# Perceiver kernel on one core: value stores of the projection on ScalarE's queue, key weights ahead of value weights, keys ahead of everything else in layer 0's streamed attention, and pairs of chunks for head 1

## The chip, the cores and the metric

One Trainium2 chip, one core of it. The kernel is one launch; its time is device microseconds from start to end of that launch. Before the change three runs took 3214.77, 3207.35 and 3210.47 us, median 3210.47 us.

## The reference

A small latent array x (128 tokens of 256 numbers) goes through four layers. Each layer attends to a long context (12544 keys of 192 numbers), then to itself (a different attention in each layer), then through a mixture of experts. Cut to what the change touches, which is the cross attention of layers 0 to 2:

```
for layer in 0, 1, 2:
    q = layernorm(x) @ Wq[layer] (+ bq)            # 128 x 256, 16 heads of 16
    k = context @ Wk[layer] (+ bk)                 # 12544 x 256
    v = context @ Wv[layer] (+ bv)                 # 12544 x 256
    p = softmax(q k^T / 4), masked in layer 0      # per head
    x = x + (p v) @ Wo[layer]
    x = x + self_attention[layer](...)
    x = x + experts[layer](...)
```

The last layer computes its cross attention in another way that the change does not touch.

## The kernel before

All is written by hand for five engines, with explicit semaphores; each engine runs its instructions in the order of the code, and a wait holds all that stands behind it on that engine.

**Projection** (`project_context`). The context is read once and the keys and values of layers 0 to 2 are made from it together. It comes in 14 halves `i` of 896 keys (`NH`; two halves make one of 7 chunks of 1792 keys). For each half there are 6 key tiles (`key_tile(i, n)`, layer `n // 2`, 10 matmuls each) and 7 value tiles (`value_tile(i, t)`, all three layers at once, 10 matmuls each). To keep float32 precision, context and weights are split into a rounded part and a rest: ScalarE rounds (`round_context`, `round_weights`), VectorE subtracts (`low_context`, `low_weights`). A key tile then goes ScalarE `high` (L365), VectorE `key_rest` (L468), ScalarE `middle` (L370), GpSimd `low` (L516): three bf16 parts, which SyncE stores to DRAM (`store_parts`, L280, 84 stores). VectorE takes value tiles out of PSUM (`take_value`, L479), and per chunk SyncE stores one 1.9 MB piece for each layer (`store_values`, L273, 21 stores), placed by hand among the stores of key parts. In half 0 the six key tiles come first, then all value tiles; VectorE makes the query (`query`, L456 to L461) behind the second key tile, and ScalarE waits for it before it goes on to the fourth key tile.

At the start SyncE's queue loads half 0 of the context, then the weights in the order Wv of layer 0, Wk and Wv of layer 1, Wk and Wv of layer 2, then half 1. ScalarE's queue loads the mask, Wk of layer 0, Wq and the key biases. The lower 64 rows of each weight are needed twice, and one DMA reads them with a leading dimension of two copies (`[[0, 2], [D, C1], [1, D]]`). Rounding and subtracting a layer's weights waits for both Wk and Wv of it.

**Streamed cross attention** (`streamed_cross_attention`, layers 0, 1 and 2; `masked` is layer 0). Head by head and chunk by chunk: unit `v` is one chunk of one head. TensorE makes scores twice. First `top(v, w)` (L699), two windows of 896 keys a unit, whose maximum VectorE takes (L854). Then, nine units later (`LEAD`), `scores(k)` (L712) with the head's maximum subtracted by an extra row, the exponential on ScalarE (L780), and `sums` (L728) with the values. The first `scores` of a layer is issued behind 18 windows: 14 of head 0 and 4 of head 1. The keys stand stacked in 96 rows; rows 96 to 98 hold ones (`ones_rows`, L602: one DMA of 3 partitions) and row 99 the mask in layer 0 (`mask_rows`). The ring `keys` holds 3 heads. SyncE fills it with 6 DMAs for each group of chunks: head 0 in groups of 2, 2, 2 and 1 chunks (`FIRST`), all other heads in groups of 4 and 3 (`HALVES`). `top` waits for the group's six DMAs; in layers 1 and 2 the first `scores` waits for the ones (`key_rows`), in layer 0 the first `top` waits for ones, mask rows and the query rows (`stack`).

In layers 1 and 2 the program order of SyncE is: head 0's first two groups, three query rows, head 0's other two groups, the ones for all three ring places, head 1's two halves, head 2's first half. In layer 0 it is: three query rows, ones, two mask rows, one more query row, head 0's four groups (each once its key parts have landed), head 1's halves, a wait for every store of the projection, late ones and mask rows, head 2.

Of the kernel before, what the change touches and what calls it, by code (L numbers as in the profile page):

```python
# [199 lines left out]
def project_context(nc, g, a):  # L200
# [7 lines left out]
    with ExitStack() as ctx:  # L208
# [18 lines left out]
        LOADS = [16 * (4 + (2 if l else 0)) for l in range(NL)]  # L227
# [23 lines left out]
        def _(sp):  # L251
# [9 lines left out]
            def load_weights(l, which):  # L261
                cols = slice(l * D, l * D + D)
                for w, name in which:
                    sp.dma_start(w_a[:, w, cols], a[f"L{l}_xattn_{name}"][0:128, :]).then_inc(sem(f"weights{l}"), 16)
                    sp.dma_start(w_b[:, w, cols], dram(a[f"L{l}_xattn_{name}"], 128 * D, [[0, 2], [D, C1], [1, D]]))\
                      .then_inc(sem(f"weights{l}"), 16)

            def store_values(c, l):
                sp.wait_ge(sem("values"), TPC * (c + 1))
                dst = dram(g.values, l * g.layer_values + c * 128 * H * TPC * VW,  # L270
                           [[H * TPC * VW, 128], [1, H * TPC * VW]])
                src = values[c % 2][:, l * H:l * H + H, :, :].rearrange("p h t e -> p (h t e)")
                sp.dma_start(dst, src).then_inc(written(f"values_out{c % 2}"), 16)  # L273
# [16 lines left out]
            for i in range(NH - 2):  # L290
                for n in range(NK2):
# [3 lines left out]
                    if i >= 2 and n == 3 + i % 2:  # L295
                        store_values(i // 2 - 1, i % 2)
                    if i >= 2 and i % 2 == 1 and n == 1:
                        store_values(i // 2 - 1, 2)
            for n in range(2 * NK2):
                store_parts((NH - 2) * NK2 + n)  # L300
                if n in (0, 2, 4):
                    store_values(NCH - 2, n // 2)
                if n in (7, 8, 9):
                    store_values(NCH - 1, n - 7)

        @block.tensor
        def _(pe):
# [24 lines left out]
            for n in range(NK2):  # L332
                pe.wait_ge(sem("weight_parts"), 2 * (n // DG + 1))
# [10 lines left out]
            pe.wait_ge(sem("drop"), 1)  # L344
            for t in range(GT):
                value_tile(0, t)
# [13 lines left out]
        def _(act):  # L360
# [20 lines left out]
            def round_weights(l):  # L381
                cols = slice(l * D, l * D + D)
                act.wait_ge(sem(f"weights{l}"), LOADS[l])
                act.copy(wh_a[:, :, cols], w_a[:, :, cols]).then_inc(sem("weights_rounded"), 1)
                act.copy(wh_b[:, :, cols], w_b[:, :, cols]).then_inc(sem("weights_rounded"), 1)

            act.dma_start(mask8[:], a["mask"].rearrange("(p n) -> p n", p=128)).then_inc(sem("mask"), 16)
            act.dma_start(w_a[:, 0, 0:D], a["L0_xattn_Wk"][0:128, :]).then_inc(sem("weights0"), 16)
            act.dma_start(w_b[:, 0, 0:D], dram(a["L0_xattn_Wk"], 128 * D, [[0, 2], [D, C1], [1, D]]))\
               .then_inc(sem("weights0"), 16)  # L390
            act.dma_start(wq, a["L0_xattn_Wq"].rearrange("(k p) n -> p k n", p=128)).then_inc(sem("wq"), 16)
            for l in range(1, NL):
                for k in range(DG):
                    act.dma_start(bk[:, l, k:k + 1], dram(a[f"L{l}_xattn_bk"], 128 * k, [[1, 128], [1, 1]]))\
                       .then_inc(sem(f"weights{l}"), 16)
            round_context(0)
            round_weights(0)
            act.wait_ge(sem("bk_zero"), 1)
            for n in range(NK2):
# [3 lines left out]
                if n < NL - 1:  # L403
                    round_weights(n + 1)
                if n == 2:
# [2647 lines left out]
```

## Time and profile before

| | |
|---|---|
| runs | 3214.77, 3207.35, 3210.47 us |
| profiled execution | 3214.21 us, of which the span from first to last instruction is 3212.5 us |
| granted clock of TensorE, mean | 0.918 |
| busy: PE, PEld, DVE, ACT, POOL | 90%, 75%, 57%, 42%, 13% |
| projection | from 3.9 to about 394 us |
| streamed attention of layers 0, 1, 2 | from 395.5, 891.7 and 1383.2 us |

PE is TensorE, PEld its weight loads, DVE VectorE, ACT ScalarE, POOL GpSimd; SPq and ACTq are the queues of SyncE and ScalarE that issue DMAs. The profile names instructions by line of the kernel before. With PE busy for 90% of the span, the time that a change can win lies in the stretches in which PE stands idle, and whoever released PE there is the thing to look at.

### The profile page before, as it was taken

The page shows a single profiled execution, that of the slowest core. Times are in us where ns is not written, and L with a number is a line of the kernel's source. Part 1 is how long each engine was busy: PE and PEld are TensorE (multiplying, and loading weights), DVE is VectorE, ACT ScalarE, POOL GpSimd, SP SyncE. Part 2 cuts the span into 40 slices and gives each one's busy share as a digit, 9 for nine tenths or more (in the row PEclk, how much of TensorE's full clock was granted, in tenths as well). Part 3 has the DMA queues.
Part 4 walks back from the last instruction along what each step waited for, and adds up shares of the span by engine and source line. Part 5 has one row for each costly group of instructions (what it writes and reads, how often), then busy time and mean ns, then how long its engine had stood idle before and what let it go on. Part 6 is the DMA issues. An engine that isn't in the chain of part 4 may idle for free. (4 is left out here: it accounts for less than half of the span.)

```text
span 3212.5 us, 66703 instructions
## 1 busy us (share of the span) xinstructions
PE 2876.2 (90%) x27158; PEld 2422.9 (75%) x27158; DVE 1841.8 (57%) x3247; ACT 1339.7 (42%) x2195; POOL 403.1 (13%) x571
## 2 busy tenths in 40 slices
PE   6999769995969995769996869999999999999968
PEld 6999737773937774637775747999999999999857
DVE  5666468864368873458883515555555555555433
ACT  3555337770127772227773202434344343443311
POOL 2444300001000000000000004020201112000000
PEclk9999879997979997779997958999999999999879
DMA  5788796742777650576750642010101010000016
GB/s 159 292 324 307 311 221 178 191 108 97 250 166 192 177 135 30 179 175 185 182 159 21 215 94 81 1 41 1 41 1 41 1 41 1 1 1 1 17 69 222
DMA packets 192366, 394.01 MB, mean 123 GB/s; under 512 B 29724, under 2 KB 161181, under 8 KB 180730
## 3 DMA queue, kind: packets, MB, share of 16 engines
q1 hardware_dynamic: 183211, 385.44, 39.9%
q10 hardware_dynamic: 8850, 4.28, 0.5%
q8 instruction: 219, 3.59, 0.5%
q14 instruction: 86, 0.70, 0.1%
HBM read 290.13 MB, written 99.52 MB: 121 GB/s over the span
## 5 line engine op out<-in xcount | busy, mean ns | idle before, releaser
L854 DVE TENSOR_REDUCE L_xattn_tops<-psum 128x1 f32<-128x896 f32 x672 | 704.2, 1084 | 195.7 <-PE psum L699 193.8
L780 ACT ACTIVATE L_xattn_probs<-psum 128x512 f32<-128x512 f32 x1176 | 612.3, 600 | 363.6 <-PE psum L712 361.3
L1853 DVE TENSOR_SCALAR_CACHE_REDUCE L_units_raw<-psum 128x448 f32<-128x448 f32 x448 | 277.7, 620 | 460.6 <-PE psum L1769 457.7
L1813 ACT ACTIVATE L_units_raw<-L_units_raw,L_units_negmax 128x896 f32<-128x896 f32 x224 | 221.7, 1037 | 591.7 <-DVE L_units_negmax L1863 591.7
L699 PE MATMUL psum<-L_xattn_keys,L_xattn_q_stack 96*128 96x448 bf16 (+1 forms) x1344 | 387.4, 372 | 83.0 <-DMA L_xattn_keys<-key_parts 57.1
L1789 PE MATMUL psum<-wide_tokens,L_units_high 128*128 128x386 f32 x1568 | 456.2, 359 | 1.4 <-DVE L_units_low L1872 1.4
L712 PEld LDWEIGHTS psum<-L_xattn_q_stack,L_xattn_keys 99*128 99x128 bf16 (+1 forms) x4704 | 306.9, 98 | 166.6 <-issue 73.8
L712 PE MATMUL psum<-L_xattn_q_stack,L_xattn_keys 99*128 99x128 bf16 (+1 forms) x4704 | 404.1, 221 | 4.4 <-POOL L_xattn_q_stack L826 2.2
L1790 PE MATMUL psum<-wide_tokens,L_units_low 128*128 128x194 f32 x1568 | 394.8, 252 | 0.0
L728 PE MATMUL psum<-L_xattn_probs,L_xattn_values 128*17 128x128 f32 x9408 | 331.9, 276 | 2.2 <-issue 1.9
L1789 PEld LDWEIGHTS psum<-wide_tokens,L_units_high 128*128 128x128 f32 x1568 | 294.5, 188 | 11.0 <-DVE L_units_low L1872 1.6
L1790 PEld LDWEIGHTS psum<-wide_tokens,L_units_low 128*128 128x128 f32 x1568 | 299.1, 191 | 0.0
L728 PEld LDWEIGHTS psum<-L_xattn_probs,L_xattn_values 128*17 128x17 f32 x9408 | 234.5, 98 | 81.2 <-ACT L_xattn_probs L780 48.7
L1872 DVE TENSOR_TENSOR L_units_low<-psum,L_units_high 128x896 fp32r<-128x896 f32 x224 | 243.5, 1087 | 2.9 <-ACT L_units_high L1821 2.9
L1821 ACT CAST L_units_high<-psum 128x896 fp32r<-128x896 f32 x224 | 192.4, 911 | 75.4 <-PE psum L1777 75.4
L699 PEld LDWEIGHTS psum<-L_xattn_keys,L_xattn_q_stack 96*128 96x128 bf16 (+1 forms) x1344 | 104.3, 100 | 122.2 <-issue 64.8
L1777 PE MATMUL psum<-band,L_units_raw 128*128 128x128 f32 x1568 | 190.1, 272 | 2.0 <-ACT L_units_raw L1813 2.0
L516 POOL TENSOR_TENSOR proj_parts<-proj_rest,proj_parts 128x896 bf16<-128x896 f32 x84 | 160.0, 1904 | 226.9 <-ACT proj_parts L370 226.9
L1765 PE MATMUL psum<-wide_high_a,wide_q_high 128*128 128x448 f32 x448 | 173.5, 387 | 2.4 <-PEq L82 2.4
L1777 PEld LDWEIGHTS psum<-band,L_units_raw 128*128 128x128 f32 x1568 | 172.9, 140 | 2.5 <-ACT L_units_raw L1813 2.5
L2734 PE MATMUL psum<-xnT,L_ffn_w 128*128 128x128 f32 x1056 | 143.3, 294 | 28.6 <-DMA L_ffn_w<-in_L_ffn_W 12.2
L2734 PEld LDWEIGHTS psum<-xnT,L_ffn_w 128*128 128x128 f32 x1056 | 138.8, 208 | 37.2 <-issue 15.3
(442 smaller groups left out, 3982.6 us busy)
## 6 DMA issues: line engine op xcount, KB each, us to landing
L_xattn_keys<-key_parts SPq DMA_DIRECT2D x270, 224.0 KB, 4.4
key_parts<-proj_parts SPq DMA_DIRECT2D x84, 672.0 KB, 4.1
L_xattn_keys<-key_parts SPq DMA_DIRECT2D x270, 168.0 KB, 3.6
values_scratch<-proj_values SPq DMA_DIRECT2D x21, 1904.0 KB, 7.6
L_ffn_w<-in_L_ffn_W SPq DMA_DIRECT2D x32, 1024.0 KB, 7.2
L_xattn_values<-values_scratch SPq DMA_DIRECT2D x45, 476.0 KB, 6.7
L_ffn_w<-in_L_ffn_w SPq DMA_DIRECT2D x16, 1024.0 KB, 5.6
L_xattn_values<-values_scratch SPq DMA_DIRECT2D x45, 357.0 KB, 4.9
```

What stands on the lines that cost most here:

```text
L699: last = pe.matmul(top_slot(n)[:, s, :], q_stack[0:P1, h, :], keys[0:P1, v % RING, key:key + WIN // 2], start=True, stop=True)
L712: last = pe.matmul(score_bank(k)[:, i * 128:i * 128 + 128], keys[0:P2, u % RING, key:key + 128], q_stack[0:P2, u // NCH, :], start=True, s ...
L728: last = pe.matmul(sum_bank[row:row + VW, :], values[:, (h * NCH + t // TPC) % RING, t % TPC, :], probs[:, at:at + 128], start=(t < 4), st ...
L780: act.activation(group_probs(k), score_bank(k), ACT.Exp).then_inc(sem("probs"), 1)
L854: dve.tensor_reduce(tops[:, h % 2, 2 * c + w:2 * c + w + 1], top_slot(n), AX.XY, ALU.max)\
L1777: last = pe.transpose(turned_banks(gr)[:, t * 128:t * 128 + 128], raw[u % 2][:, key:key + 128], g.ident)
L1789: pe.matmul(out, high[gr][:, cols], rhs, start=(tile == 0), stop=False, skip_group_check=True)
L1790: last = pe.matmul(out[:, 0:C + 2], low[gr][:, cols], rhs[:, 0:C + 2], start=False, stop=(tile == TPC - 1), skip_group_check=True)
L1813: act.activation(half, half, ACT.Exp, bias=new).then_inc(sem("probs"), 1)
L1853: dve.tensor_scalar(raw[u % 2][:, s * SUB:s * SUB + width], bank(g, s % 2, 0, width), 0.0, None, ALU.add, ALU.max, accum_out=tops[:, h, s: ...
L1872: dve.tensor_tensor(low[gr][:], turned_banks(gr), high[gr][:], ALU.subtract).then_inc(sem("low"), 1)
L2734: last = pe.matmul(bank(g, 2 * slot + half, j * T, j * T + T), buf[par][:, k, col:col + 128], g.xnT[:, k, :], start=(k == 0), stop=(k == D ...
```

## The change

There are four edits. (1) Weights: Wk of all layers is loaded first, as one DMA of 128 rows and two DMAs of 64 rows each, Wq and the biases move to SyncE's queue behind them, then Wv. Rounding and subtracting is split: key weights layer by layer, value weights of all layers in one go; VectorE's `low_context(1)` moves behind the sixth key tile, ScalarE's `round_context(1)` behind the fifth. (2) The 21 value stores move from SyncE's queue to ScalarE's, at three places of a half that `STORES` lists. (3) In layer 0's streamed attention SyncE begins with head 0's keys; query rows, two mask rows and the last query row go to ScalarE's queue, the ones behind head 0's first pair. (4) In all three streamed layers head 1 is filled in pairs too, each with its own semaphore; in layers 1 and 2 the ones go behind head 1's first pair.

```diff
+        STORES = [(2 * c + 2, n) for c in range(NCH - 1) for n in (1, 3, 5)] + [(NH - 1, n) for n in (2, 3, 4)]
...
             load(0)
-            load_weights(0, ((1, "Wv"),))
             for l in range(1, NL):
-                load_weights(l, ((0, "Wk"), (1, "Wv")))
+                load_weights(l, 0, "Wk", sem(f"key_weights{l}"))
+            sp.dma_start(wq, a["L0_xattn_Wq"].rearrange("(k p) n -> p k n", p=128)).then_inc(sem("wq"), 16)
+            for l in range(1, NL):
+                for k in range(DG):
+                    sp.dma_start(bk[:, l, k:k + 1], dram(a[f"L{l}_xattn_bk"], 128 * k, [[1, 128], [1, 1]]))\
+                      .then_inc(sem(f"key_weights{l}"), 16)
+            for l in range(NL):
+                load_weights(l, 1, "Wv", sem("value_weights"))
             load(1)
...
-                    if i >= 2 and n == 3 + i % 2:
-                        store_values(i // 2 - 1, i % 2)
-                    if i >= 2 and i % 2 == 1 and n == 1:
-                        store_values(i // 2 - 1, 2)
...
+            def round_value_weights():
+                act.wait_ge(sem("value_weights"), 16 * 3 * NL)
+                act.copy(wh_a[:, 1, :], w_a[:, 1, :]).then_inc(sem("value_weights_rounded"), 1)
+                act.copy(wh_b[:, 1, :], w_b[:, 1, :]).then_inc(sem("value_weights_rounded"), 1)
+
+            def store_values(c, l):
+                act.wait_ge(sem("values"), TPC * (c + 1))
...
+                act.dma_start(dst, src).then_inc(written(f"values_out{c % 2}"), 16)
...
                 if n == 2:
+                    round_value_weights()
                     act.wait_ge(sem("qparts"), 1)
...
-                if n == 3:
+                if n == 4:
                     round_context(1)
...
                     high(u)
                     middle(u - 1)
+                    c, l = divmod(STORES.index((i, n)), NL) if (i, n) in STORES else (0, NL)
+                    if l < NL:
+                        store_values(c, l)
...
                 if n == 3:
-                    low_context(1)
+                    low_value_weights()
+            low_context(1)
             for t in range(GT):
                 take_value(0, t)
...
     def groups(h):
-        return HALVES if h else FIRST
+        return HALVES if h > 1 else PAIRS
...
                 if masked:
-                    sp.wait_ge(g.drain.sem("query_out"), 16)
-                    for row in range(3):
-                        stack_rows(sp, row)
-                    sp.wait_ge(g.drain.sem("mask_out"), 16)
-                    ones_rows(sp, 0, 2 * NCH, sem("key_rows"))
-                    for p in range(2):
-                        mask_rows(sp, p * NCH, sem("mask_rows"))
...
-                    for c, n in groups(0):
+                    for c, n in PAIRS:
                         for r in range(DG):
                             sp.wait_ge(g.drain.sem(f"parts_out{r}"), 16 * 2 * (c + n))
                         fill_keys(0, c, n)
+                        if c == 0:
+                            ones_rows(sp, 0, 2 * NCH, sem("key_rows"))
+                    for c, n in PAIRS:
+                        fill_keys(1, c, n)
+                    drained(sp)
...
                 else:
...
-                    for c, n in groups(0)[2:]:
+                    for c, n in PAIRS[2:]:
                         fill_keys(0, c, n)
-                    ones_rows(sp, 0, RING, sem("key_rows"))
+                    for c, n in PAIRS:
+                        fill_keys(1, c, n)
+                        if c == 0:
+                            ones_rows(sp, 0, RING, sem("key_rows"))
...
                     act.wait_ge(g.drain.sem("query_out"), 16)
+                    for row in range(3):
+                        stack_rows(act, row)
...
+                if masked:
+                    act.wait_ge(g.drain.sem("mask_out"), 16)
+                    for p in range(2):
+                        mask_rows(act, p * NCH, sem("mask_rows"))
...
+                    drained(act)
                 act.wait_ge(sem("stack"), STACK)
```

SyncE's queue at the start of layer 1's streamed attention (layer 2 reads the same); 16x3584 is one DMA of a pair of chunks, 16x7168 one of a half of four. Before:

```order
L630 DMA L_xattn_keys<-key_parts 16x3584 x12
L599 DMA L_xattn_q_stack<-query_parts 16x16x128 x3
L630 DMA L_xattn_keys<-key_parts 16x3584 x6
L630 DMA L_xattn_keys<-key_parts 16x1792 x6
L602 DMA L_xattn_keys<-ones_row 3x21x1792
L630 DMA L_xattn_keys<-key_parts 16x7168 x6
L630 DMA L_xattn_keys<-key_parts 16x5376 x6
L630 DMA L_xattn_keys<-key_parts 16x7168 x6
```

And with the change:

```order
L645 DMA L_xattn_keys<-key_parts 16x3584 x12
L614 DMA L_xattn_q_stack<-query_parts 16x16x128 x3
L645 DMA L_xattn_keys<-key_parts 16x3584 x6
L645 DMA L_xattn_keys<-key_parts 16x1792 x6
L645 DMA L_xattn_keys<-key_parts 16x3584 x6
L617 DMA L_xattn_keys<-ones_row 3x21x1792
L645 DMA L_xattn_keys<-key_parts 16x3584 x12
L645 DMA L_xattn_keys<-key_parts 16x1792 x6
L645 DMA L_xattn_keys<-key_parts 16x7168 x6
```

Head 1's first pair has moved ahead of the ones; its other chunks stay behind them.

ScalarE in half 0 of the projection, from the rounding of layer 2's weights (`proj_wh`) to that of the next half of the context (`proj_high_a`, `proj_both_b`). Before:

```order
L384 CAST proj_wh_a<-proj_w_a 128x2x256
L385 CAST proj_wh_b<-proj_w_b 128x2x256
L365 ACTIVATE proj_parts<-psum,proj_bk 128x896
L370 CAST proj_parts<-proj_rest 128x896
L407 DMA query_parts<-proj_values 128x6x128
L365 ACTIVATE proj_parts<-psum,proj_bk 128x896
L370 CAST proj_parts<-proj_rest 128x896
L376 ACTIVATE proj_high_a,proj_sums<-proj_raw_a 128x896
L378 ACTIVATE proj_both_b,proj_sums<-proj_raw_b 128x896
```

And with the change:

```order
L378 CAST proj_wh_a<-proj_w_a 128x256
L379 CAST proj_wh_b<-proj_w_b 128x256
L359 ACTIVATE proj_parts<-psum,proj_bk 128x896
L364 CAST proj_parts<-proj_rest 128x896
L383 CAST proj_wh_a<-proj_w_a 128x768
L384 CAST proj_wh_b<-proj_w_b 128x768
L410 DMA query_parts<-proj_values 128x6x128
L359 ACTIVATE proj_parts<-psum,proj_bk 128x896
L364 CAST proj_parts<-proj_rest 128x896
L359 ACTIVATE proj_parts<-psum,proj_bk 128x896
L364 CAST proj_parts<-proj_rest 128x896
L370 ACTIVATE proj_high_a,proj_sums<-proj_raw_a 128x896
```

The casts of a layer's weights are half as wide, the value weights come as two wide casts ahead of the query's store, and the second context is rounded one key tile later.

SyncE's queue at the start of layer 0's streamed attention. Before:

```order
L599 DMA L_xattn_q_stack<-query_parts 16x16x128 x3
L602 DMA L_xattn_keys<-ones_row 3x14x1792
L606 DMA L_xattn_keys<-mask_row 1x12544 x2
L641 DMA L_xattn_q_stack<-ones_bf 1x16x128
L630 DMA L_xattn_keys<-key_parts 16x3584 x18
L630 DMA L_xattn_keys<-key_parts 16x1792 x6
```

And with the change:

```order
L645 DMA L_xattn_keys<-key_parts 16x3584 x6
L617 DMA L_xattn_keys<-ones_row 3x14x1792
L645 DMA L_xattn_keys<-key_parts 16x3584 x12
L645 DMA L_xattn_keys<-key_parts 16x1792 x6
L645 DMA L_xattn_keys<-key_parts 16x3584 x18
L645 DMA L_xattn_keys<-key_parts 16x1792 x6
```

Query and mask rows have left this queue for ScalarE's, and the first pair of keys stands in front of the ones.

## Rows read from the trace of the kernel before

**Rows 1.** Windows: PE, PEld, DVE, ACT, POOL busy (count), PEclk, DMA share, GB/s.
```profile
100.00:300.00 200.00, 199.54 (x1048) 188.28 (x1047) 122.66 (x122) 104.57 (x129) 91.92 (x49) 1.00 0.87 322
395.00:423.00 28.00, 0.00 (x0) 0.00 (x0) 0.25 (x2) 0.00 (x0) 2.05 (x3) 0.50 0.98 280
```

**Rows 2.** Timeline, start of layer 1's streamed attention: start, us, engine, line, idle before.
```profile
905.88 1.65 PE L699 MATMUL psum<-L_xattn_keys,L_xattn_q_stack 96*128 96x448 bf16 x4 [8.80 <-DMA L_xattn_q_stack<-query_parts]
...
913.87 11.26 SPq L630 DMA_DIRECT2D L_xattn_keys<-key_parts  x18
...
930.10 1.68 PE L699 MATMUL psum<-L_xattn_keys,L_xattn_q_stack 96*128 96x448 bf16 x4 [9.50 <-DMA L_xattn_keys<-key_parts]
...
934.02 1.06 PE L712 MATMUL psum<-L_xattn_q_stack,L_xattn_keys 99*128 99x128 bf16 x8
```

**Rows 3.** Timeline, start of layer 2's streamed attention.
```profile
1397.46 1.65 PE L699 MATMUL psum<-L_xattn_keys,L_xattn_q_stack 96*128 96x448 bf16 x4 [9.23 <-DMA L_xattn_q_stack<-query_parts]
...
1405.45 11.27 SPq L630 DMA_DIRECT2D L_xattn_keys<-key_parts  x18
...
1422.83 1.68 PE L699 MATMUL psum<-L_xattn_keys,L_xattn_q_stack 96*128 96x448 bf16 x4 [10.66 <-DMA L_xattn_keys<-key_parts]
...
1426.76 1.06 PE L712 MATMUL psum<-L_xattn_q_stack,L_xattn_keys 99*128 99x128 bf16 x8
```

**Rows 4.** Timeline, half 0 of the projection.
```profile
12.67 0.95 ACT L376 ACTIVATE proj_high_a<-proj_raw_a 128x896 fp32r<-128x896 f32 x1 [2.87 <-DMA proj_raw_b<-in_ctxT]
...
14.67 1.09 DVE L431 TENSOR_TENSOR proj_low_a<-proj_raw_a,proj_high_a 128x896 fp32r<-128x896 f32 x1 [4.65 <-ACT proj_both_b L378]
...
16.99 0.62 ACT L384 CAST proj_wh_a<-proj_w_a 128x512 fp32r<-128x512 f32 x1 [2.35 <-DMA proj_w_b<-in_L_xattn_Wv]
...
18.25 0.68 DVE L450 TENSOR_TENSOR proj_wl_b<-proj_w_b,proj_wh_b 128x512 fp32r<-128x512 f32 x1
...
19.08 1.09 PE L314 MATMUL psum<-proj_high_a,proj_wh_a 128*128 128x448 f32 x2 [9.81 <-DVE proj_wl_b L450]
...
30.61 0.62 ACT L384 CAST proj_wh_a<-proj_w_a 128x512 fp32r<-128x512 f32 x1 [3.77 <-DMA proj_w_b<-in_L_xattn_Wv]
...
37.29 1.09 PE L314 MATMUL psum<-proj_high_a,proj_wh_a 128*128 128x448 f32 x2 [6.31 <-DVE proj_rest L468]
```

**Rows 5.** Timeline, end of the projection and start of layer 0's streamed attention.
```profile
395.50 8.64 SPq L599 DMA_DIRECT2D L_xattn_q_stack<-query_parts  x3
...
408.14 22.91 SPq L630 DMA_DIRECT2D L_xattn_keys<-key_parts  x36
...
423.48 1.65 PE L699 MATMUL psum<-L_xattn_keys,L_xattn_q_stack 100*128 100x448 bf16 x4 [36.11 <-DMA L_xattn_keys<-key_parts]
...
439.08 1.67 PE L699 MATMUL psum<-L_xattn_keys,L_xattn_q_stack 100*128 100x448 bf16 x4 [0.88 <-DMA L_xattn_keys<-key_parts]
...
443.01 1.06 PE L712 MATMUL psum<-L_xattn_q_stack,L_xattn_keys 100*128 100x128 bf16 x8
```

**Rows 6.** DMA issues of the whole span, on the page.
```profile
L_xattn_keys<-key_parts SPq DMA_DIRECT2D x270, 224.0 KB, 4.4
```

**Rows 7.** DMA issues from 912 to 926 us: count, KB each, median us to landing.
```profile
DMA  9985615229512194999216998129729900990979
...
L_xattn_keys<-key_parts SPq DMA_DIRECT2D x12, 224.0 KB, 9.2
...
L_xattn_keys<-ones_row SPq DMA_DIRECT2D x1, 220.5 KB
```

**Rows 8.** DMA engines from 8 to 24 us in 40 slices: busy tenths, GB/s.
```profile
DMA  7899999941111111382111111164111113721111
GB/s 186 196 254 225 233 232 245 155 111 55 44 46 49 49 46 46 90 254 72 41 46 49 49 49 49 46 220 164 49 49 46 49 49 108 256 69 46 49 49 49
```

**Rows 9.** Instructions on the values' scratch: issue ns min/median/max, first and last start.
```profile
L273 SPq DMA_DIRECT2D values_scratch<-proj_values x21: 477/486/1341, 103.1 to 389.6; - x21
```

**Rows 10.** Groups by line, ACT, 60 to 380 us: busy, mean ns, idle before.
```profile
L365 ACT ACTIVATE proj_parts<-psum,proj_bk 128x896 bf16<-128x896 f32 x74 | 74.5, 1007 | 144.7 <-PE psum L314 144.7
```

More of the change, by code:

```diff
@@ L226, in project_context @@
         sums = st.sb("sums", [128, 2, NH])
-        LOADS = [16 * (4 + (2 if l else 0)) for l in range(NL)]
+        KEY_LOADS = [16 * (3 + (2 if l else 0)) for l in range(NL)]
         spare = values[1][:].rearrange("p h t e -> p (h t e)")
@@ L259, in load, with load_weights @@
                       .then_inc(sem(f"ctx{i % 2}"), 16)
-            def load_weights(l, which):
+            def load_weights(l, w, name, landed):
                 cols = slice(l * D, l * D + D)
[L263 to L273, printed above, removed]
+                sp.dma_start(w_a[:, w, cols], a[f"L{l}_xattn_{name}"][0:128, :]).then_inc(landed, 16)
+                for copy in range(2):
+                    sp.dma_start(w_b[copy * C1:copy * C1 + C1, w, cols], a[f"L{l}_xattn_{name}"][128:C, :])\
+                      .then_inc(landed, 16)
             def store_parts(u):
@@ L388, in _ @@
[L388 to L395, printed above, removed]
+                act.wait_ge(sem(f"key_weights{l}"), KEY_LOADS[l])
@@ new lines, in store_values @@
+            def store_values(c, l):
+                act.wait_ge(sem("values"), TPC * (c + 1))
+                dst = dram(g.values, l * g.layer_values + c * 128 * H * TPC * VW,
+                           [[H * TPC * VW, 128], [1, H * TPC * VW]])
+                src = values[c % 2][:, l * H:l * H + H, :, :].rearrange("p h t e -> p (h t e)")
+                act.dma_start(dst, src).then_inc(written(f"values_out{c % 2}"), 16)
+            act.dma_start(mask8[:], a["mask"].rearrange("(p n) -> p n", p=128)).then_inc(sem("mask"), 16)
@@ L396, in _ @@
+            act.dma_start(w_a[:, 0, 0:D], a["L0_xattn_Wk"][0:128, :]).then_inc(sem("key_weights0"), 16)
+            for copy in range(2):
+                act.dma_start(w_b[copy * C1:copy * C1 + C1, 0, 0:D], a["L0_xattn_Wk"][128:C, :])\
+                   .then_inc(sem("key_weights0"), 16)
             round_context(0)
-            round_weights(0)
+            round_key_weights(0)
             act.wait_ge(sem("bk_zero"), 1)
@@ L624, in fill_keys @@
                 def fill_keys(h, c, n):
-                    slot, landed = h % DEEP * NCH + c, sem(f"fill{h % DEEP}_{c}" if h else f"first_{c}")
+                    slot, landed = h % DEEP * NCH + c, sem(f"fill{h % DEEP}_{c}" if h > 1 else f"first{h}_{c}")
                     for row, part in enumerate(KEY_ROWS):
@@ L647, in _ @@
                         fill_keys(0, c, n)
+                        if c == 0:
[3 more added lines that the diff above has]
+                    drained(sp)
+                    ones_rows(sp, 2 * NCH, NCH, sem("late_rows"))
+                    mask_rows(sp, 2 * NCH, sem("late_rows"))
                 else:
-                    for c, n in groups(0)[:2]:
+                    for c, n in PAIRS[:2]:
                         fill_keys(0, c, n)
@@ L654, in _ @@
                     sp.wait_ge(sem("stack"), STACK)
-                    for c, n in groups(0)[2:]:
+                    for c, n in PAIRS[2:]:
                         fill_keys(0, c, n)
-                    ones_rows(sp, 0, RING, sem("key_rows"))
-                for h in range(1, H + 1):
-                    if masked and h == 2:
-                        drained(sp)
-                        ones_rows(sp, 2 * NCH, NCH, sem("late_rows"))
-                        mask_rows(sp, 2 * NCH, sem("late_rows"))
+                    for c, n in PAIRS:
+                        fill_keys(1, c, n)
+                        if c == 0:
+                            ones_rows(sp, 0, RING, sem("key_rows"))
+                for h in range(2, H + 1):
                     for c, n in HALVES:
@@ L694, in top @@
                     if w == 0 and c in dict(groups(h)):
-                        pe.wait_ge(sem(f"fill{h % DEEP}_{c}" if h else f"first_{c}"), 96 * fills(h))
+                        pe.wait_ge(sem(f"fill{h % DEEP}_{c}" if h > 1 else f"first{h}_{c}"), 96 * fills(h))
                     at_least(pe, sem("maxed"), n - 1)
```

58 lines of the change are left out of this document (29 added, 29 removed).

## Prediction

> **What bounds the kernel now.** I read the table of windows first, then the timeline of PE at each stage's start, then the DMA issues and their landing times. In the projection's middle PE is busy for 199.5 of 200 us, with ScalarE at 104.6 us and the DMA engines at a share of 0.87 [rows 1]: nothing that is taken off ScalarE, VectorE or a queue there shortens anything, unless PE itself gets less to do, and it does not. What is left are stretches in which PE stands. From 395 to 423 us it does nothing at all, while the DMA engines are at 0.98 [rows 1]. In layers 1 and 2 it stops once behind the 14 windows of head 0, for 9.50 and 10.66 us, each time released by head 1's keys [rows 2, 3]. In half 0 of the projection it waits 9.81 us for the first key tile and 6.31 us for the fifth [rows 4]. The four edits aim at these four places, and the sum is made place by place.
>
> **Layers 1 and 2: the ones take over the wait.** The first scores come at 934.02 and 1426.76 us, 28.1 and 29.3 us behind the first top [rows 2, 3]. With no wait this stretch is set by VectorE's maxima: in layer 0 it is 443.01 - 423.48 = 19.5 us with one wait of 0.88 in it [rows 5], so 18.65. The earliest scores would be 924.5 and 1416.1, and the most that can be won is the wait itself, 9.5 and 10.7.
>
> Why are head 1's keys late? Their first half is six DMAs behind the ones on SyncE's queue. They are issued from 913.87 on, 0.63 us each (18 in 11.26), so the sixth is out at 917.6 and PE goes on at 930.10: 12.5 us [rows 2]. In layer 2 it is 1409.2 to 1422.83, 13.6 us [rows 3]. DMAs of this size land in 4.4 us as a rule, and in this stretch in 9.2 [rows 6, 7]. So what stands behind the ones loses 12.5 - 4.4 = 8.1 and 13.6 - 4.4 = 9.2 us. The busy tenths of these microseconds fall to 1 and 2 again and again [rows 7]: few of the 16 engines work, as on one DMA with 3 rows.
>
> With the change head 1's first pair, four of its first windows, goes out ahead of the ones and should be there within a microsecond of the need: out at 917.1, needed at 920.6 (905.88 and the 439.08 - 0.88 - 423.48 = 14.7 us that 14 windows took in layer 0 [rows 5]). But the first scores wait for the ones too. These now go out six DMAs later, at 917.6 and 1409.2, hold for 8.1 and 9.2 us, and need about 2.4 us (an estimate: the six DMAs' 4.4 less their own moving) to be told: 928.1 and 1420.8. Head 1's second pair stands behind them and is needed right after the first two groups of scores; I put 1.3 us on that. Gains: 934.0 - 928.1 - 1.3 = 4.6 and 1426.8 - 1420.8 - 1.3 = 4.7 us. Bounds: 0.5 (the second pair takes nearly all of it back) to the whole waits, 9.5 and 10.7. Head 2's first half is out later by the pair's own 3.8 us and needed five units on, which leaves it some 2 us; no term for it.
>
> The price of the ones can also be had from a page. The Trainium skill (DMA: Bandwidth & Descriptors, Rules for kernel authors) says that a DMA whose outermost dimension is smaller than 16 runs on at most as many engines as that dimension; with the ceiling of 435 GB/s in its Specifications, 3 of 16 engines would move the ones' 220.5 KB in 2.7 us (an estimate from that page), and the sum would end at rival A. The trace agrees on the few engines and not on the price.
>
> **Half 0 of the projection.** PE's first key tile at 19.08 follows VectorE's last subtraction, that follows ScalarE's rounding at 16.99, and that a weight DMA of Wv [rows 4]. The second long wait, 6.31 us, ends with the third `key_rest`, which stands behind the query on VectorE, behind layer 2's weights, behind a rounding that waited 3.77 us for Wv [rows 4]. Meanwhile most slices show a tenth of the DMA engines busy and 46 to 49 GB/s [rows 8]: the loads with a leading dimension of two crawl, and they go. First wait: if half 0's context lands no sooner, ScalarE starts at 12.67 as before, VectorE's two subtractions (1.09 each from 14.67) end at 16.9 and two of half width (0.68 / 2 each) at 17.6, so 1.5 us are won. If the context itself, released at 12.67 amid these loads, comes 2.4 us sooner, 3.9. I take 2.5. Second wait: the 3.77 us of waiting go, 6.31 shrinks to 2.5. Against this stands the moved `low_context(1)`: 2.2 us of VectorE (two of 1.09) now stand between the sixth `key_rest` and the first `take_value`, and the second rounding of context (two of 0.95) ahead of the sixth `high`; the third value tile waits for a PSUM place behind these. That costs 0 to 4.1 us; I take 2.2, since part of it falls beside the first two value tiles. Term: 2.5 + 3.8 - 2.2, about 4 us (bounds -1 and 7.5).
>
> **The value stores on ScalarE.** 21 issues of 0.48 us in the median, 1.34 at worst with the queue full [rows 9]. ScalarE waits there for nothing: the values it asks for were taken in an earlier half, or before the previous `middle` in the last one. Behind each stands a `high`, and `high` itself waits 144.7 us in all for PE [rows 10], some 2 us a tile, four times an issue. So 0 in the middle. In the last half, where PE waits for the chain of the last five key tiles, three issues cost 0 to 3 us; but these go into the next place's wait, which the DMA engines set.
>
> **Layer 0's first top.** Head 0's keys are issued from 395.5 instead of 408.14, but PE starts at 423.48 [rows 5] after 28 us in which the engines were at 0.98 [rows 1]. They owe the stores of the last chunk, the query rows, ones, masks and the first pair, and after the change just the same before the first top may run. So 0; by the issue times alone it would be 408.14 - 395.50 = 12.6. Gone is the 0.88 us at 439.08 [rows 5], as head 1's pair lands sooner than a half. Term: 0.5 us (bounds -2 and 10). The Trainium skill (DMA: Bandwidth & Descriptors, Issuing engines are not separate DMA queues) says that DMAs of all issuing engines run on the same 16 and only the issuing time is saved; by it no part of those 12.6 comes back. The share of 0.98 speaks for the page.
>
> **Sum.** 4 + 0 + 0.5 + 4.6 + 4.7 = 13.8 us off the profiled execution's 3214.21 us, that is 3200.4. That execution lies 3.7 us above the median of the runs, 3210.47; for the median the same sum gives 3196.7, and I predict 3197.
>
> **Rivals.** (A) The ones take no longer than another DMA of their size: 220.5 KB beside 224 KB that land in 4.4 us [rows 7, 6]. Then they are there at 922.0 and 1413.6, before the earliest scores, layers 1 and 2 give 9.5 + 10.7, the sum is 24.7: 3186. Against it: the 8 to 9 us in both layers. (B) The ones and the second pair take it all back, 1 us left in each layer: 4.5 + 2 = 6.5, 3204. For it: everything from the ones on shares the same few engines, so each later group is late by the same hold. Against it: the second pair is small, and three units lie between it and the next. (C) Layer 0 really starts sooner, because the issue on SyncE (8.64 us for three query rows) and not the engines held the keys: 10 us more, 23.8 in all, 3187. Against it the 0.98. (D) Slower: ScalarE is held at each store as long as SyncE was at worst, 1.34 us, and PE waits each time, because the held `high` comes too late for the two key places in PSUM. 21 x 1.34 = 28 us, less 13.8: 3225. It decides from 0.66 us of PE's time for each store on (13.8 / 21). Against it the 2 us that `high` waits for PE. (E) Half 0 wins nothing, since the new stall at the third value tile (4.1) and a lower granted clock after it eat the rest: 9.8, 3201, still near my forecast and counted with it.
>
> **Chances.** Forecast 0.55 (own range 3190 to 3203), A 0.13, B 0.18, C 0.07, D 0.07. A measurement of this kernel tells about 0.2%, 6.4 us, from no change. Faster by more than that means below 3204.0: the forecast nearly whole, A, C and half of B, 0.80. Within 0.2%: the other half of B and the rest of the forecast, 0.13. Slower: D, 0.07. Range for 8 in 10: 3182, which takes in A and C, to 3208, which takes in B; D and the best sum of all bounds stay outside.
>
> **What would show it.** In layers 1 and 2 PE's wait at head 1's first unit is gone, and the first scores wait instead, some 4 to 6 us, released by the ones (or by nothing the profile names); first scores 22 to 24 us behind the first top. In layer 0 the first top stays 26 to 30 us behind the end of the projection, with the DMA engines at 0.95 or more. In half 0 the first key tile stands at 15 to 18 us, the wait before the fifth is 2 to 4, and a new one of up to 4 stands before the third value tile. PE at 199 of 200 us in the projection's middle, and ScalarE's `high` still waiting for PE. A first score at 19 us in layers 1 and 2 would show A, a wait before the second pair B, and idle PE behind ScalarE in the projection's middle D.

## The result, and the profile after

Twenty runs of the changed kernel took 3200.47 to 3213.37 us, median 3204.22, beside a median of 3210.8 (20 runs) for the kernel before: ratio 0.998, 95% interval 0.9974 to 0.9987. That is 6.6 us faster, where 13.8 were forecast. The profiled execution took 3206.04 us, its span is 3204.3.

Both kernels run the same 27158 matmuls in the same order, so the n-th of one can be laid over the n-th of the other, and each jump in the difference of their starts ("shift"; minus is sooner) is a place where time is won or lost. The places of the forecast come first.

**Half 0.** PE's waits in the changed kernel (timeline of PE: start, length, engine and line, operation, in brackets the idle time ahead of it and what ended it):

```profile
16.22 1.08 PE L307 MATMUL psum<-proj_high_a,proj_wh_a 128*128 128x448 f32 x2 [6.77 <-DVE proj_wl_b L456]
...
31.94 1.08 PE L307 MATMUL psum<-proj_high_a,proj_wh_a 128*128 128x448 f32 x2 [4.22 <-DVE proj_rest L482]
...
46.56 1.01 PE L317 MATMUL psum<-proj_wh_a,proj_high_a 128*128 128x384 f32 x2 [4.02 <-DVE proj_values L493]
```

Against [rows 4] the first key tile is 2.87 us sooner and the fifth 5.35, but the third value tile, which did not wait before, waits 4.02 us: the shift goes from -5.2 to -1.0. Behind it two matmuls take 0.84 us instead of 0.51 until 51.2, at a granted clock of 0.50, the lower of its two levels (1.00 in the kernel before in the same stretch): that costs another 2.5 us, and the shift ends at +1.5. The timelines of VectorE and GpSimd in the same stretch show why:

```profile
24.68 1.90 POOL L531 TENSOR_TENSOR proj_parts<-proj_rest,proj_parts 128x896 bf16<-128x896 f32 x1 [18.15 <-ACT proj_parts L364]
24.94 1.92 DVE L453 TENSOR_TENSOR proj_wl_a<-proj_w_a,proj_wh_a 128x256 fp32r<-128x256 f32 x1
26.79 0.41 DVE L456 TENSOR_TENSOR proj_wl_b<-proj_w_b,proj_wh_b 128x256 fp32r<-128x256 f32 x1
27.65 2.01 POOL L531 TENSOR_TENSOR proj_parts<-proj_rest,proj_parts 128x896 bf16<-128x896 f32 x1 [1.07 <-ACT proj_parts L364]
27.96 1.99 DVE L473 TENSOR_TENSOR proj_values<-proj_values 128x256 f32<-128x256 f32 x1
...
33.11 1.90 POOL L531 TENSOR_TENSOR proj_parts<-proj_rest,proj_parts 128x896 bf16<-128x896 f32 x1 [3.45 <-ACT proj_parts L364]
33.31 2.51 DVE L461 TENSOR_TENSOR proj_wl_a<-proj_w_a,proj_wh_a 128x768 fp32r<-128x768 f32 x1
...
41.56 1.89 POOL L531 TENSOR_TENSOR proj_parts<-proj_rest,proj_parts 128x896 bf16<-128x896 f32 x1 [1.69 <-ACT proj_parts L364]
41.76 2.64 DVE L437 TENSOR_TENSOR proj_low_a<-proj_raw_a,proj_high_a 128x896 fp32r<-128x896 f32 x1
44.43 1.09 DVE L438 TENSOR_TENSOR proj_both_b<-proj_raw_b,proj_both_b 64x896 fp32r<-64x896 f32 x1
```

L453 takes 1.92 us where its twin L456 takes 0.41; L437 takes 2.64 and L438 1.09. Each long one starts behind a `low` of GpSimd (POOL) and ends a good part of its own length after that ends: 41.56 + 1.89 = 43.45, and 43.45 + 0.95 = 44.40. Four such cases (L453, L473, L461, L437) cost some 1.5 us each. The Trainium skill (SBUF — State Buffer, SBUF: two separate sides) calls the pair of ports that VectorE and GpSimd share "an exclusive lock, not a bandwidth split"; these rows agree. The kernel before has one such case, so the price could be read from its profile: its L458 and L460 are the same cast, one alone and one behind a `low`.

```profile
32.98 0.29 DVE L458 CAST proj_values<-proj_values 128x256 bf16<-128x256 f32 x1
33.56 1.92 POOL L516 TENSOR_TENSOR proj_parts<-proj_rest,proj_parts 128x896 bf16<-128x896 f32 x1 [4.74 <-ACT proj_parts L370]
33.77 1.85 DVE L460 CAST proj_values<-proj_values 128x256 bf16<-128x256 f32 x1
```

**Layer 0's start.** The first top comes at 422.39, after 34.87 us of idling, beside 36.11 in [rows 5]. From 395 to 423 us the DMA engines are at a share of 1.05: as forecast, the earlier issue (head 0's keys from 399.39 us on instead of 408.14) buys next to nothing. The wait now ends with the ones, no longer with the keys. In the projection's middle PE is busy for 199.54 of 200 us, as in [rows 1].

**Layers 1 and 2.** PE of the changed kernel, columns as above; the first tops stand at 908.66 and 1395.03:

```profile
923.72 1.83 PE L708 MATMUL psum<-L_xattn_keys,L_xattn_q_stack 96*128 96x448 bf16 x4 [0.34 <-DVE L_xattn_tops L872]
931.99 1.01 PE L721 MATMUL psum<-L_xattn_q_stack,L_xattn_keys 99*128 99x128 bf16 x8 [3.86 <-DMA L_xattn_keys<-ones_row]
934.61 0.93 PE L708 MATMUL psum<-L_xattn_keys,L_xattn_q_stack 96*128 96x448 bf16 x2 [1.61 <-DMA L_xattn_keys<-key_parts]
...
958.89 0.28 PE L721 MATMUL psum<-L_xattn_q_stack,L_xattn_keys 99*128 99x128 bf16 x2 [1.42 <-issue]
...
1418.41 1.01 PE L721 MATMUL psum<-L_xattn_q_stack,L_xattn_keys 99*128 99x128 bf16 x8 [3.91 <-DMA L_xattn_keys<-ones_row]
1421.04 0.93 PE L708 MATMUL psum<-L_xattn_keys,L_xattn_q_stack 96*128 96x448 bf16 x2 [1.61 <-DMA L_xattn_keys<-key_parts]
```

This is the forecast picture: no wait at head 1 ([rows 2, 3]: 9.50, 10.66), the ones hold the first scores (23.3 and 23.4 us behind the first top), the second pair 1.61 us. Then, within 30 us, layer 1 loses the gain again: from 3.1 us ahead (against its own first top) to 1.6 behind. Part of it is waits that name no releaser ("issue"), as at 958.89; behind that one the granted clock is 0.66 from 959 to 964 us, where it was 1.00 from 951 to 957. Ahead of it, from 956.0 to 957.6 us, the table of DMA queues has one packet of 16384 bytes on a queue named "instruction" (queue, packets, MB, share of the 16 engines):

```profile
q8 instruction: 1, 0.02, 4.9%
```

**Layer 3.** The largest jump lies where no line is changed. PE waits for layer 3's 19 loads (before, after):

```profile
1871.25 1.06 PE L1579 MATMUL psum<-xnT,L_q_q_down 128*32 128x128 f32 x4 [24.05 <-DMA L_q_ipa_b<-in_ctxT]
```

```profile
1861.83 1.06 PE L1597 MATMUL psum<-xnT,L_q_q_down 128*32 128x128 f32 x4 [16.34 <-DMA L_q_ipa_b<-in_ctxT]
```

The table of windows for these waits, before and after (the last two columns are the DMA share and GB/s):

```profile
1847.00:1871.00 24.00, 0.21 (x1) 0.00 (x0) 0.42 (x1) 0.00 (x0) 0.00 (x0) 0.50 0.98 228
```

```profile
1845.00:1862.00 17.00, 0.66 (x3) 0.26 (x3) 0.59 (x2) 0.00 (x0) 0.00 (x0) 0.50 1.02 301
```

The engines are equally full and move 228 or 301 GB/s. The 928 packets of 4096 bytes take 276 ns in the median before and 179 after; in the rest of the program packets of that size take 159 ns in the median in both kernels.

### The profile page after: what moved, and what is told of

Read it like the earlier page. It is cut to its first block and busy times, and to the rows that moved or that the text cites. A ratio compares the mean times of both kernels' runs of the same rounds, so it can differ in the third digit from the quotient of the medians.

```text
span 3204.3 us, 66751 instructions
## 1 busy us (share of the span) xinstructions
PE 2884.9 (90%) x27158; PEld 2426.5 (76%) x27158; DVE 1847.2 (58%) x3249; ACT 1340.4 (42%) x2197; POOL 404.1 (13%) x571
## 5 line engine op out<-in xcount | busy, mean ns | idle before, releaser
L482 DVE SCALAR_TENSOR_TENSOR proj_rest<-psum,proj_bk,proj_parts 128x896 f32<-128x896 f32 x84 | 96.7, 1151 | 120.9 <-ACT proj_parts L359 115.4
```

## The experiments

Times are ratios to the kernel before on the same chip, with the 95% interval; where no ratio is given, there is one profiled run.

**The four edits alone.** Weights alone (edit 1):

```diff
-            load_weights(0, ((1, "Wv"),))
+                load_weights(l, 0, "Wk", sem(f"key_weights{l}"))
```

> The kernel before with edit 1 alone (key weights first, value weights in one go, moved low_context(1) and round_context(1)). Theory L (what half 0 wins is lost again at the third value tile, because VectorE's subtractions are held while GpSimd runs): first key tile 2 to 3 us and fifth key tile about 5 us sooner than before, then a stall of about 4 us before the third value tile, and from 60 us on a shift within 1 us of zero; the whole within 2 us of the kernel before. Rival (the predicted term): 4 us faster, and the shift at 60 us is -4.

0.9994 (0.9985 to 1.0003). Fifth key tile 4.8 us sooner, then 5.00 us of waiting at the third value tile, shift +2.2 from 60 us on. Theory L holds in its course; stall and shift came out larger than the 4 us and the 1 us that it gave.

Pairs alone (edit 4):

```diff
-        return HALVES if h else FIRST
+        return HALVES if h > 1 else PAIRS
```

> The kernel before with edit 4 alone (head 1 in pairs in all three streamed layers, in layers 1 and 2 the ones behind head 1's first pair). Theory P (the gain in layers 1 and 2 is real, and what is lost behind the first scores in layers 0 and 1 is chance or belongs to the other edits): the first scores of layers 1 and 2 come 22 to 24 us behind the first top, and the whole is 6 to 9 us faster. Rival (the finer fills of head 1 cost later what they win): the first scores come as early, but the shift of PE against before grows by 3 to 4 us within 20 us after them in layers 0 and 1, and the whole is 2 to 4 us faster.

1.0009 (0.9999 to 1.0018): no gain, less than theory P's 6 to 9 us and than the rival's 2 to 4. In layer 1 the course is the rival's:

```profile
928.20 1.01 PE L715 MATMUL psum<-L_xattn_q_stack,L_xattn_keys 99*128 99x128 bf16 x8 [4.13 <-DMA L_xattn_keys<-ones_row]
930.61 0.93 PE L702 MATMUL psum<-L_xattn_keys,L_xattn_q_stack 96*128 96x448 bf16 x2 [1.39 <-DMA L_xattn_keys<-key_parts]
940.26 0.40 PE L731 MATMUL psum<-L_xattn_probs,L_xattn_values 128*17 128x128 f32 x3 [1.03 <-issue]
```

Against the layer's first top it is 3.0 us ahead behind the pair and 0.6 at 981 us. In layer 0 nothing of the kind is seen: from the first top to 500 us the shift grows by 1.5 us, as in profiles without the edit (up to 2.4).

Stores and layer 0 together (edits 2 and 3), then each alone:

```diff
-                sp.dma_start(dst, src).then_inc(written(f"values_out{c % 2}"), 16)
+                act.dma_start(dst, src).then_inc(written(f"values_out{c % 2}"), 16)
```

> The kernel before with edits 2 and 3 alone (value stores on ScalarE's queue; in layer 0 keys first on SyncE, the query and mask rows on ScalarE; head 1 in halves as before). Theory N (the DMA engines set layer 0's start): first top 26 to 30 us behind the end of the projection as before, the whole within 2 us of before. Rival 1 (these edits cost what layer 0 loses behind its first scores): the shift of PE grows by 3 to 4.5 us between 443 and 500 us and the whole is 2 to 4 us slower. Rival 2 (the issue on SyncE set it): first top 8 to 12 us sooner.

0.9968 (0.9956 to 0.9979), faster than theory N and Rival 1 allowed, and without Rival 2's early first top, which waits 35.27 us here; layer 0 is as before. Of this kernel's shift of -6.7 at the end, -7.5 us come at layer 3's loads, where it waits 16.59 us.

> The kernel before with edit 2 alone (the 21 value stores on ScalarE's queue). Edits 2 and 3 together measured about 10 us faster than before, and their trace showed it in layer 3, where TensorE's wait for the stage's loads fell from 24.0 to 16.6 us although no line there is changed. Theory S (the loads of layer 3 are faster because SyncE's queue has carried fewer or other DMAs before, and the value stores are what it no longer carries): layer 3's wait is 16 to 17 us and the whole 6 to 10 us faster than before. Rival R (it is edit 3's single-row DMAs): layer 3's wait is 21 to 24 us, the whole within 3 us of before. Rival C (the wait differs by chance from run to run): anything from 16 to 24 us, with no relation to the edit.

0.9970 (0.9957 to 0.9984), wait 15.90 us: theory S.

```diff
-                    for row in range(3):
-                        stack_rows(sp, row)
+                    for row in range(3):
+                        stack_rows(act, row)
```

> The kernel before with edit 3 alone (in layer 0 keys first on SyncE, query and mask rows on ScalarE). Theory S: layer 3's wait 21 to 24 us, the whole within 3 us of before. Rival R: layer 3's wait 16 to 17 us, the whole 6 to 10 us faster.

1.0013 (1.0002 to 1.0023), wait 22.21 us: theory S. Its first top waits longer than before's 36.11:

```profile
427.55 1.68 PE L690 MATMUL psum<-L_xattn_keys,L_xattn_q_stack 100*128 100x448 bf16 x4 [41.20 <-DMA L_xattn_q_stack<-ones_bf]
```

**The same kernels again**, nothing edited:

> The kernel before, unchanged, for a second profile. If layer 3's wait belongs to the kernel it is 24 us again (22 to 25); if it is chance it may be 16 to 24. PE's single stalls at the borders of some 122 matmuls (0 to 2.7 us behind the first scores of layers 0 and 1) are expected at the same instructions but with other sizes.

> The changed kernel, unchanged, for a second profile. Layer 3's wait 16 to 17 us if it belongs to the kernel. The stalls behind the first scores (2.65 us in layer 0; 0.42 and 1.58 us in layer 1) come back with the same sizes if the change makes them, with other sizes or not at all if they are chance.

Layer 3: 21.32 us before, 16.14 after, so it goes with the kernel. The 2.49 us stall of the first profile in layer 0 (453.32) is absent in the second, so its size is chance. In layer 1 the second profile is 3.4 us ahead behind the pair and 0.6 in the end; in layer 2, 4.5 and 1.0.

**Half 0 in another order**, in the changed kernel:

```diff
-            low_key_weights(0)
+            for l in range(NL):
+                low_key_weights(l)
...
-                if n == 1:
+                if n == 0:
+                    low_value_weights()
+                if n == 4:
                     query()
...
+                if t == 2:
+                    low_context(1)
```

> The changed kernel with half 0 in another order: all three layers' key weights rounded and subtracted ahead of the first key tile, the value weights behind the first key_rest, the query behind the fifth, low_context(1) behind the third take_value, the store of the query behind the sixth high. None of these subtractions then lies beside GpSimd's low in front of a key tile. Theory L: no wait over 1.5 us between the first key tile and the third value tile, the end of half 0 is 9 to 13 us sooner than in the changed kernel, and the whole is 3191 to 3196. Rival (the wait at the third value tile is that of the moved context and its roundings alone, and the lock is a side show): the stall moves behind the third value tile, 2 to 5 us are won, the whole is 3199 to 3202. Rival 2 (the loads of the weights come too late for rounding first): first key tile 2 to 4 us later, nothing won.

0.9940 (0.9927 to 0.9954), 3195.82 us. From 60 us on it is 10.9 us ahead of the changed kernel. Theory L's numbers came out, its rival's did not. But several things were moved at once, so how much of the 10.9 us is GpSimd's hold, and how much is work taken out of VectorE's way and the clock that stays up, was not measured apart. The subtractions of the value weights, 2.51 us and 0.94 before, now lie ahead of the first `low`:

```profile
22.17 0.95 DVE L460 TENSOR_TENSOR proj_wl_a<-proj_w_a,proj_wh_a 128x768 fp32r<-128x768 f32 x1
23.03 0.95 DVE L463 TENSOR_TENSOR proj_wl_b<-proj_w_b,proj_wh_b 128x768 fp32r<-128x768 f32 x1
```

PE's largest wait behind the first key tile is 0.69 us, and its granted clock from 20 to 60 us is 1.00 instead of 0.83 (windows, this kernel and then the changed one):

```profile
20.00:60.00 40.00, 37.60 (x196) 33.97 (x195) 28.06 (x31) 20.74 (x27) 14.45 (x8) 1.00 0.48 159
```

```profile
20.00:60.00 40.00, 31.71 (x139) 29.32 (x139) 26.68 (x26) 16.60 (x25) 9.61 (x5) 0.83 0.39 127
```

**The ones first**, on top of that:

```diff
+                    ones_rows(sp, 0, RING, sem("key_rows"))
                     for c, n in PAIRS[:2]:
```

> The changed kernel with the reordered half 0, and in layers 1 and 2 the ones as the very first DMA on SyncE's queue, ahead of head 0's keys. Theory O (the ones' hold of 8 to 9 us is what the first scores wait for, and at the start of the stage it lies beside the norm and the query): first top no later than before (8.7 to 9.3 us of waiting), first scores 19 to 20 us behind it without a wait of their own and no wait at the second pair; 3.7 + 1.4 = 5.1 us less waiting in each of the two layers, the whole 20 to 29 us faster than before. Rival 1 (head 0's keys now stand behind the hold): first top 3 to 6 us later, the gain is gone, 15 to 19 us faster than before as with the reordered half 0 alone. Rival 2 (what is won at the first scores is lost again at late instruction fetches): first scores early, shift given back within 30 us.

0.9947 (0.9929 to 0.9965): Rival 1.

```profile
901.11 1.65 PE L706 MATMUL psum<-L_xattn_keys,L_xattn_q_stack 96*128 96x448 bf16 x4 [14.84 <-DMA L_xattn_q_stack<-query_parts]
```

The first top waits 14.84 us instead of 9.31; the first scores follow 19.3 us behind it without a wait. The hold is moved, not hidden. Its length can be read from the DMA packets here: the ones are 63 packets of 3584 bytes, three at a time, from 881.85 to 891.07 us. The first take 140 ns each, most later ones 400 to 590 ns, while keys are moved beside them; at 140 ns throughout, 21 in a row would take 2.9 us (an estimate from these packets).

**Half 0's order and the stores' move, without edits 3 and 4:**

> The projection of the changed kernel with the reordered half 0, the streamed attention of the kernel before: edits 1 (mended) and 2 without 3 and 4. Theory (edits 3 and 4 are worth nothing to 3 us either way, the mended half 0 about 12 us and the stores' move 7 to 10 us): 17 to 22 us faster than before, the same as or up to 3 us faster than the kernel with all edits and the reordered half 0 (18.8 us faster). Rival (edits 3 and 4 are worth their own 5 us): 13 to 15 us faster than before.

0.9947 (0.9930 to 0.9964), 3195.31 us: level with the version that has all four edits (3195.82), so what edits 3 and 4 add is too little to be seen.

**What makes layer 3's loads faster?** The loads issued by ScalarE, in the kernel before and in the changed one:

```diff
-            def load(dst, src):
-                sp.dma_start(dst, src).then_inc(sem("loads"), 16)
+            def load(dst, src):
+                act.dma_start(dst, src).then_inc(sem("loads"), 16)
```

> The kernel before with layer 3's loads (the 19 of its query preparation and the first chunk of context) issued by ScalarE, whose queue has carried little; the value stores stay on SyncE. Theory Q (the slow loads are a condition of SyncE's queue that the value stores left behind): TensorE's wait is 15 to 17 us and the 4096-byte packets take a median of 165 to 180 ns. Rival (the condition lies in the memory, the data's place or the 16 engines, whoever issues): wait 21 to 24 us, median 250 to 285 ns.

> The changed kernel with layer 3's loads issued by ScalarE. So far seven kernels with the value stores on SyncE wait 21 to 24 us for these loads, whoever issues them, and seven with the stores on ScalarE 16 to 18 us. Theory M (what counts is where the stores were issued, not the queue of the loads): 16 to 18 us. Rival (ScalarE's queue is slow for these loads anyway, and SyncE's is slow only where it carried the stores): 21 to 24 us.

22.27 us (ratio 1.0000, 0.9989 to 1.0012) and 17.17: the queue of the loads does not matter. Small loads on SyncE's queue in the changed kernel, and on ScalarE's in the kernel before:

```diff
+                sp.dma_start(small[:], dram(a["ctxT"], 0, [[NK, 128], [1, 16]])).then_inc(sem("small"), 16)
```

> The changed kernel with 21 small loads (128 rows of 64 bytes each, into a tile that nothing reads) on SyncE's queue at the places where the value stores stood. Theory D (what matters is how many descriptors SyncE's queue has carried before layer 3): the wait there is 21 to 24 us again and the whole about that of the kernel before. Rival B (it is the bytes, or what the stores do in the projection): wait 16 to 17 us, the whole as the changed kernel's.

> The kernel before with 21 small loads on ScalarE's queue at the places where the changed kernel has its stores; the stores stay on SyncE. If what counts is that ScalarE's queue is in use during the projection, layer 3's wait is 16 to 18 us; if it is that SyncE's no longer carries the stores, 21 to 24 us.

16.97 us (0.9976, 0.9963 to 0.9989) and 22.77: neither the number of SyncE's descriptors nor the use of ScalarE's queue. The 4-byte loads moved away:

```diff
-                load(alpha[:, i:i + 1], row_view(a[f"{n}{which}_alpha"], 0, 1))
+                act.dma_start(alpha[:, i:i + 1], row_view(a[f"{n}{which}_alpha"], 0, 1)).then_inc(sem("loads"), 16)
```

> The kernel before with layer 3's three loads of one number to 128 partitions (384 packets of 4 bytes) on ScalarE's queue, the other 16 and the chunk on SyncE as before. Theory A (these small packets bring the engines out of step, and where they do depends on what the queue carried before): the wait falls from 21 to 24 us to 17 us or less. Rival: it stays at 20 to 24 us.

21.13 us, 0.9990 (0.9980 to 1.0000): not these. Last, some stores on either queue:

```diff
+                if 6 <= c < 7:
+                    store_values(c, l)
```

> The kernel before with only layer 0's seven value stores on ScalarE's queue, fourteen stay on SyncE. If the stores on SyncE slow layer 3's loads in proportion, the wait is 19 to 22 us; if it is enough that ScalarE's queue carries some, 16 to 18 us; if every one has to be off SyncE's, 21 to 24 us.

> The changed kernel with the three value stores of chunk 0 back on SyncE's queue (early in the projection), the other 18 on ScalarE's. With 14 or 21 of them on SyncE's queue layer 3's wait was 21 to 24 us, with none 16 to 18 us. If any store on SyncE's queue is enough: 21 to 24 us. If it is the number of them, or their place near the projection's end: 16 to 18 us.

> The changed kernel with the three value stores of the last chunk back on SyncE's queue, the other 18 on ScalarE's. If any store on SyncE's queue is enough, or those near the projection's end: layer 3's wait 21 to 24 us. If it is the number of them: 16 to 18 us, as with the first three.

| value stores on SyncE's queue | layer 3's wait, us |
|---|---|
| all 21 (eight profiles) | 21.05 to 24.05 |
| 14 | 23.07 |
| the last 3 | 23.68 |
| the first 3 | 19.98 |
| none (nine profiles) | 15.90 to 18.28 |

In the one profile of each, three late stores are enough for the long wait, and three early ones give something between. So the move of the stores is shown to be the cause; by what mechanism is open: the loads' own queue, the count of small descriptors, the use of ScalarE's queue and the 4-byte loads are ruled out; what state the stores leave behind for 1450 us was not found. With the last three on SyncE's queue, layer 0's first top also waits 40.52 us: edit 3 needs the late stores to be elsewhere.

## Why the prediction was wrong

The direction and the wide range (3182 to 3208) held; the forecast's own range, 3190 to 3203, was missed by 1.2 us, and the sum did not hold. Two of its terms were lost, and the gain that was measured is one it had put at nothing. In the mean of the profiles with an edit against those without, the account is +1.1 us for half 0, -0.9 for layer 0's start, -1.6 and -0.4 for layers 1 and 2 (up to some 30 and 50 us behind their first scores), and -5.5 for layer 3 (16.7 against 22.2): -7.3, where -6.6 was measured. The account is rough: at one place single profiles differ by 1 to 3 us, in layer 2 by more, and by the times of its own run edit 4 gains nothing (1.0009). That the wide range held is luck: the places of the forecast give 1.8 of its 13.8 us, and the rest comes from a place that the forecast does not name. That the time is rival B's 3204 is luck for the same reason.

- **Half 0, term 4: failed.** The first key tile came as written (in 15 to 18 us). The second wait was 4.22 us, just outside the 2 to 4, and won 2.1 of 3.8 us: VectorE runs without a pause from 23.80 us to the end of the third `key_rest` at 31.80, and two of the four long operations (L453, L473) lie in it, where the kernel before had one. The failed step that turned the term round is the price of the moved `low_context(1)`, "I take 2.2": the stall was 4.02, for the two subtractions took 3.7 us together, 1.55 of them behind GpSimd, and the lower clock behind the stall cost 2.5 more. The durations were taken from rows in which VectorE ran alone; the new order put three subtractions right behind a `key_rest` and one into the query, each just when GpSimd starts a `low`. Rival E named the outcome, though not GpSimd's part in it.
- **Layers 1 and 2, terms 4.6 and 4.7: the mechanism right as far as it goes, the sum too short.** In the mean of eight profiles with the edit against eleven without (the kernel with the ones first is left out), the first scores come 5.2 us sooner in both layers (5.9 and 6.0 forecast), and the second pair costs 1.3 and 1.2 us for the 1.3 taken. The failed step is that the sum ends there. Behind it 2.2 and 3.5 us are lost: 1.1 and 1.5 in waits for no data, the rest in matmuls that take longer, as at the lower clock behind such a wait. The traces place these waits at matmuls 7877, 7998 and 8120 in layer 1 and 13662, 13783 and 13905 in layer 2, each 121 or 122 apart. In the streamed attention of all twenty profiles there are 107 waits of over 0.1 us that name no releaser, and each ends 1.2 to 1.7 us behind the end of a 16384-byte packet of the queue "instruction"; only some 4% of the time lies so close behind one. So PE waits there for its own code, as it seems, which comes through the same DMA engines as the keys (share 0.86 from 932 to 990 us). No experiment took this wait away by itself. B's size came out, on this other path.
- **Value stores, 0: right in the projection** (199.54 us), and D fell. Wrong for the kernel: this edit alone measured 9.6 us, most of it in layer 3. The wait of 24.05 us stood in the profile before and is missing from the prediction's list of stretches in which PE stands; that the stores' queue bears on it could not be read there.
- **Layer 0, term 0.5: right within a microsecond.** The wait at head 1 is gone, and the first top's is 34.87 and 35.00 us against 36.11 and 36.06; with the stores' move alone it is 34.29, so edit 3 has no part in that. C fell. That the edit costs some 5 us if the stores stay on SyncE's queue was not seen.
- A is refuted by 3.86 and 3.91 us at the ones.

## What to carry to other kernels

When work is moved along VectorE's program, look at what GpSimd does at the new place: here operations from SBUF to SBUF that started behind one of GpSimd's ended only after it, and an order of half 0 that keeps most of them apart was worth more (10.9 us) than all four edits (6.6). A wait removed ahead of a stretch with full DMA engines may pay only in part: here 5.2 us at the first scores left 1.6 and 0.4. And lay the whole of two traces over each other, matmul by matmul, with a second profile of each: the gain may lie far behind the change.

## What the hardware showed that was not expected

- VectorE's 128x256 float32 subtraction takes 0.41 us alone and 1.92 behind GpSimd's; a copy out of PSUM beside it (46.38 in the kernel before, 0.95 us) is not held.
- Loads of 4096-byte rows run at 228 or 301 GB/s with equally full engines, depending on which queue issued other stores, the last of them 1450 us earlier.
- PE stalls of 0.1 to 3.2 us at borders of some 122 matmuls, 1.2 to 1.7 us behind the end of a 16384-byte packet of instructions; their sizes differ from run to run.
- The ones' 63 packets run three at a time and take 9.2 us in all: 140 ns each at first, 400 to 590 beside the keys.
